# Late attentions of a four-layer gated block: mask terms added on TensorE in bfloat16, maximum and difference read from PSUM, products of the identity left out

## The chip, the cores and the metric

One Trainium2 chip, all eight of its cores. Each core runs the same program on its own eighth of the output rows (two groups of four batch rows; the first two layers are computed by every core for all 64 rows, see below). The metric is device time of the slowest core in microseconds (us). Engines are named as in the profile: PE is TensorE, PEld its weight loads, DVE is VectorE, ACT is ScalarE, POOL is GpSimd, SP issues DMA.

## The reference

A residual stream `x` (64 x 128 x 128, float32) passes four layers. Each adds a gated cross attention over a context of 77 tokens and then a gated feed-forward; every one starts with a normalisation of `x`. The change touches only the attentions of layers 2 and 3. Cut to what matters (16 heads of 8 columns):

```
# layer 2: scores, additive mask, softmax, then a second weighting of the probabilities
logits = einsum(q, k) / sqrt(dh);  neg = (1.0 - mask) * -1e9
attn = softmax(logits + neg) * group_prob
out = einsum(attn, v) @ wo + wo_b
# layer 3: where() puts -1e9 in place of a masked score
scores = where(mask == 0, -1e9, einsum(q, k) * scale)
out = einsum(softmax(scores), v) @ Wo.T + bo
x = x + tanh(g_xattn[l]) * out
```

The mask of layer 2 is given per query and key, that of layer 3 per key.

## The kernel before, in words

Layers 0 and 1 (to about 1670 us of the span) run over all groups of four batch rows. What follows, the class `Late`, handles only the core's own two groups A and B: attention 2, feed-forward 2 (routed, gated), attention 3, feed-forward 3 (routed). The order of work on each engine is written out by hand; there is no planner. Waits are on semaphores.

An attention handles a group in eight **halves** i = 0 to 7 (batch row i // 2, eight of 16 heads). For each half:

- `pe_scores`: two float32 products of 32 rows by 308 columns (four heads of 77 keys each) into two PSUM banks (line 783). Banks alternate between two pairs, so half n waits until half n-2 has been read.
- `dve_mask_scores`: VectorE adds (layer 2) or takes the minimum (layer 3) of the scores in PSUM and a float32 mask term into the buffer `sm` in SBUF (line 912).
- `dve_softmax`: maximum of `sm` (line 920), then `sm` minus maximum in place (line 922).
- `act_exps`: ScalarE, exponential in place (line 837). `dve_sums`: sum (927) and reciprocal (930).
- GpSimd: in layer 2 the product with the group weights (`pool_weight_probs`, 869), in both the product with the reciprocal (`pool_normalise`, 878).
- `pe_turn`: first six products of the identity with itself into a PSUM bank that the transposes then overwrite (line 792, `IDLE = 6`); they wait for nothing but that bank. Then it waits for the normalised half and does eight transposes (797). ScalarE copies them out in two pieces (844).
- `pe_attend`, once for two halves: 16 products with the values (809).

TensorE goes through scores(i+2), turn(i) and, for even i, attend. Into group A's halves are put the keys (757), values (762), transposed input (252) and queries (771) of group B; into group B's halves A's output product (817) and the start of the next feed-forward. VectorE goes through mask(i+2), sums(i+1), maximum and difference of (i+2), and between halves values (890), output (936), statistics and normalisation (225, 230, 244). The product of keys and head mask is GpSimd's (`pool_mask_keys`, 856). Into late halves GpSimd has subtractions that split feed-forward weights: lines 1401 and 1402 after the first half of layer 2, line 2414 four times at the end of layer 3.

The functions that the change touches:

## Time and profile before

| what | us |
|---|---|
| median of three runs | 2037.93 (2034.54 to 2137.22) |
| the profiled execution | 2035.95 |
| its slowest core (3), first to last instruction | 2034.0 |
| spans of all eight cores | 2017.2 to 2034.0 |
| attention 2, first to last maximum | 1678.1 to 1752.8 |
| attention 3, first to last maximum | 1837.5 to 1907.9 |

All times are of that one profiled execution on core 3. Times in rows count from the start of the span. The three execution times differ mostly by the third one, which lies 5% above the others.

### The profile page before, as it was taken

The page shows a single profiled execution, that of the slowest core. Times are in us where ns is not written, and L with a number is a line of the kernel's source. Part 1 is how long each engine was busy: PE and PEld are TensorE (multiplying, and loading weights), DVE is VectorE, ACT ScalarE, POOL GpSimd, SP SyncE. Part 2 cuts the span into 40 slices and gives each one's busy share as a digit, 9 for nine tenths or more (in the row PEclk, how much of TensorE's full clock was granted, in tenths as well). Part 3 has the DMA queues.
Part 4 walks back from the last instruction along what each step waited for, and adds up shares of the span by engine and source line. Part 5 has one row for each costly group of instructions (what it writes and reads, how often), then busy time and mean ns, then how long its engine had stood idle before and what let it go on. Part 6 is the DMA issues. An engine that isn't in the chain of part 4 may idle for free.

```text
span 2034.0 us, 48817 instructions; the slowest of 8 cores (2017.2 to 2034.0 us)
## 1 busy us (share of the span) xinstructions
PE 1874.5 (92%) x19894; PEld 1464.1 (72%) x19894; DVE 1345.6 (66%) x3611; ACT 1109.7 (55%) x1661; POOL 648.2 (32%) x654
## 2 busy tenths in 40 slices
PE   5999999959999999799999999999998878768899
PEld 3666666748888888577777777777776346556798
DVE  3777777556665663667777766676775688647753
ACT  2555555433434442577777777777775653423421
POOL 3222222105555554323333333333332116434400
PEclk9999999869999999899999999999999898988999
DMA  7000000025445542000000000000000000121000
GB/s 208 9 9 9 9 9 9 3 66 122 90 85 106 105 86 48 7 5 5 5 5 5 8 5 5 5 5 5 2 1 1 21 25 1 43 84 42 2 2 11
DMA packets 32165, 64.59 MB, mean 32 GB/s; under 512 B 5369, under 2 KB 10088, under 8 KB 31176
## 3 DMA queue, kind: packets, MB, share of 16 engines
q1 hardware_dynamic: 30848, 61.11, 12.5%
q8 instruction: 159, 2.61, 0.5%
q10 hardware_dynamic: 1096, 0.37, 0.1%
q14 instruction: 62, 0.51, 0.1%
HBM read 60.39 MB, written 1.08 MB: 30 GB/s over the span
## 4 chain that ended last, share of the span: by engine, by line
PE 64%; DVE 7%; issue 4%; ACT 2%; POOL 1%; DMA 1%; DVEq 0%; SPq 0%; POOLq 0%; ACTq 0%
PE psum L1090 7%; PE psum L1560 6%; PE psum L1512 5%; PE psum L1514 4%; PE psum L1513 4%; PE psum L1068 3%; PE psum L1070 3%; PE psum L1069 3%; PE psum L1526 3%; PE psum L1541 3%; PE psum L1586 3%; PE psum L2382 3%; PE psum L1550 3%; PE psum L2138 3%; PE psum L1593 2%
## 5 line engine op out<-in xcount | busy, mean ns | idle before, releaser
L1817 POOL TENSOR_TENSOR sb_arena<-sb_arena 128x1024 f32<-128x1024 f32 x64 | 122.0, 1906 | 440.7 <-DVE sb_arena L1901 440.7
L1173 POOL TENSOR_TENSOR sb_arena<-sb_arena 128x512 f32<-128x512 f32 x128 | 165.1, 1300 | 175.3 <-DVE sb_arena L1283 121.0
L1889 DVE TENSOR_REDUCE sb_arena<-sb_arena 77x16 f32<-77x1024 f32 (+1 forms) x128 | 154.2, 1205 | 70.0 <-ACT sb_arena L1678 49.7
L1283 DVE TENSOR_TENSOR sb_arena<-sb_arena,psum 128x512 f32<-128x512 f32 x144 | 97.6, 685 | 142.4 <-PE psum L1070 90.6
L1512 PE MATMUL psum<-sb_rounded 128*77 128x512 f32 (+1 forms) x384 | 182.3, 475 | 3.9 <-DVE sb_rounded L1882 3.9
L541 ACT ACTIVATE sb_arena<-psum 77x1024 f32<-77x1024 f32 x128 | 130.8, 1023 | 92.2 <-PE psum L428 92.2
L1146 ACT ACTIVATE sb_arena<-psum 128x512 f32<-128x512 f32 x144 | 86.2, 598 | 167.8 <-PE psum L1070 164.7
L1090 PEld LDWEIGHTS psum<-sb_f_down,sb_arena 128*128 128x128 f32 x1152 | 150.2, 192 | 17.2 <-POOL sb_arena L1173 6.5
L1090 PE MATMUL psum<-sb_f_down,sb_arena 128*128 128x128 f32 x1152 | 153.0, 276 | 3.1 <-POOL sb_arena L1173 3.0
L236 POOL TENSOR_TENSOR sb_ln_ve<-sb_ln_mom,sb_eps 128x4 f32<-128x4 f32 x72 | 20.5, 284 | 424.6 <-DVE sb_ln_mom L230 424.6
L1513 PE MATMUL psum<-sb_rounded 128*77 128x512 f32 (+1 forms) x384 | 151.8, 395 | 0.0
L1514 PE MATMUL psum<-sb_rounded 128*77 128x512 f32 (+1 forms) x384 | 151.8, 395 | 0.0
L1068 PE MATMUL psum<-sb_rounded 128*128 128x512 f32 x320 | 141.7, 443 | 0.0
L1560 PEld LDWEIGHTS psum<-sb_arena 128*128 128x128 f32 x1024 | 121.4, 191 | 14.2 <-issue 10.4
L1070 PE MATMUL psum<-sb_rounded 128*128 128x512 f32 x320 | 127.9, 400 | 0.0
L1560 PE MATMUL psum<-sb_arena 128*128 128x128 f32 x1024 | 126.7, 277 | 1.2 <-ACT sb_arena L1700 1.2
L1069 PE MATMUL psum<-sb_rounded 128*128 128x512 f32 x320 | 127.3, 398 | 0.0
L626 DVE TENSOR_REDUCE sb_arena<-psum 128x8 f32<-128x616 f32 x128 | 101.3, 792 | 32.0 <-PE psum L408 32.0
L408 PE MATMUL psum<-sb_arena 32*128 32x308 f32 x512 | 103.7, 480 | 5.4 <-DVE sb_arena L626 5.4
L244 DVE TENSOR_SCALAR sb_arena<-sb_x,sb_ln_mom,sb_ln_rstd 128x128 f32<-128x128 f32 x228 | 89.2, 452 | 14.9 <-POOL sb_ln_rstd L238 14.9
L1909 DVE TENSOR_TENSOR sb_arena<-psum,sb_arena 77x1024 f32<-77x1024 f32 x64 | 78.1, 1221 | 24.6 <-PE psum L1514 19.6
L1512 PEld LDWEIGHTS psum<-sb_rounded 128*77 128x77 f32 (+1 forms) x384 | 61.5, 160 | 40.8 <-issue 19.4
(315 smaller groups left out, 4570.1 us busy)
## 6 DMA issues: line engine op xcount, KB each, us to landing
sb_arena<-f_spread SPq DMA_DIRECT2D x32, 1024.0 KB
sb_arena<-in_ctx_T_dram SPq DMA_DIRECT2D x16, 154.0 KB, 2.2
sb_arena<-in_ctx_tok_dram SPq DMA_DIRECT2D x16, 154.0 KB
sb_x<-in_x_dram SPq DMA_DIRECT2D x2, 1216.0 KB, 17.0
sb_x_wide<-f_spread SPq DMA_DIRECT2D x1, 2048.0 KB
sb_arena<-f_spread SPq DMA_DIRECT2D x1, 2048.0 KB
sb_x_wide<-in_f_w_dram SPq DMA_DIRECT2D x1, 2048.0 KB, 15.7
sb_x<-in_f_w_dram SPq DMA_DIRECT2D x4, 512.0 KB, 6.9
```

Source lines behind the costliest of these rows:

```text
L541: act.activation(a.pT[m % 2][:, 2 * hf:2 * hf + 2, :], k.psum[0:S, a.ST[2 * hf]:a.ST[2 * hf] + 2, :], ACT.Exp).then_inc(s["exp"], 1)
L1068: pe.matmul(out, high, f.xh[g.u], start=True, stop=False)
L1069: pe.matmul(out, high, f.xl[g.u], start=False, stop=False)
L1070: return pe.matmul(out, low, f.xh[g.u], start=False, stop=True)
L1090: last = pe.matmul(k.bank(f.Y)[:, t * P:(t + 1) * P], f.h[c % f.ring][:, t * P:(t + 1) * P], w.down[:, c, :], start=(c == 0 and t == 0), s ...
L1173: pool.tensor_tensor(f.h[c % f.ring], f.prod[c % 2], f.spread[g.u][:, c, :], ALU.mult).then_inc(s["h"], 1)
L1512: pe.matmul(bank, high[:, own], w_high[:, cols], start=True, stop=False)
L1513: pe.matmul(bank, high[:, own], w_low[:, cols], start=False, stop=False)
L1514: last = pe.matmul(bank, low[:, own], w_high[:, cols], start=False, stop=True)
L1560: last = pe.matmul(k.bank(f.O)[:, b * P:(b + 1) * P], f.qts[:, p, :], f.ms[:, p, :], start=(p == 0), stop=(p == f.pairs - 1))
L1817: pool.tensor_tensor(q, q, f.inv[1].unsqueeze(2).broadcast_to([P, HEADS, f.hd]), ALU.mult).then_inc(s["qn"], 1)
L1889: dve.tensor_reduce(f.ss[j][0:n], f.sq[j][0:n].rearrange("p (h d) -> p h d", h=HEADS), AX, ALU.add).then_inc(s["ss" + e], 1)
```

## The change

The mask terms of both layers become bfloat16 (`mb`, 0 or -998244352, which bfloat16 holds exactly). After its two score products TensorE adds, into the same two banks, the bfloat16 identity times the mask term (a row of 77 keys, repeated for four heads). VectorE takes the maximum straight from PSUM and subtracts straight from PSUM into `sm`; its mask instruction is gone. The scores' banks come free with the difference (`sub`), where before it was with the mask instruction (`biased`). In layer 3 the sum would not replace a masked score, so GpSimd multiplies the keys of each group by a 0/1 mask once (in place, 128 x 308) before the head masks. The six products of the identity in `pe_turn`, and the wait on the bank ahead of them, are gone. The arena of SBUF grows from 21600 to 22240 words.

```diff
@@ -701,7 +700,7 @@
 
 
     SC, PT, MISC, PV = (0, 2), (4, 5), 6, 7
-    IDLE = 6
+    TERMS = 3
 
     def __init__(a, k):
         a.k = k
...
@@ -724,11 +723,12 @@
         a.yt = k.cut(T, P)
         words = k.OWN * T * S
         a.cT = late.dead(words)
-        a.mf, a.mi, a.gp = {}, {}, {}
+        a.mi, a.mb, a.gp = {}, {}, {}
         for stage in ("attn2", "attn3"):
             v = late.dead(words)
-            a.mf[stage] = v.rearrange("p (b s) -> p b s", s=S)
+            a.keep = v.rearrange("p (b s) -> p b s", s=S)
             a.mi[stage] = v.bitcast(I32).rearrange("p (b s) -> p b s", s=S)
+            a.mb[stage] = k.cut(k.OWN * T, S, dt=BF16)
         a.gp["attn2"] = late.dead(words).rearrange("p (b s) -> p b s", s=S)
         a.attT = late.dead(TILE)
 
...
@@ -777,19 +777,22 @@
             pe.wait_ge(s["qT"], w.G0 + g.n + 1)
         if hf == 0:
             pe.wait_ge(s["KM"], (w.G0 + g.n) * T + b + 1)
-        wait(pe, s["biased"], n - 1)
+        wait(pe, s["sub"], n - 1)
+        if i == 0 and g.n == 0:
+            pe.wait_ge(s["mask"], a.TERMS)
         for r in range(2):
             p0 = (2 * hf + r) * ROWS
-            last = pe.matmul(k.bank(a.SC[hf] + r)[:, 0:HPR * S], a.qT[g.u][p0:p0 + ROWS, b * P:(b + 1) * P],
-                             a.KM[g.u][p0:p0 + ROWS, b, :, :], start=True, stop=True)
+            pe.matmul(k.bank(a.SC[hf] + r)[:, 0:HPR * S], a.qT[g.u][p0:p0 + ROWS, b * P:(b + 1) * P],
+                      a.KM[g.u][p0:p0 + ROWS, b, :, :], start=True, stop=False, skip_group_check=True)
+        for r in range(2):
+            last = pe.matmul(k.bank(a.SC[hf] + r)[:, 0:HPR * S].rearrange("p (j s) -> p j s", j=HPR), k.ident_b[:],
+                             a.mb[w.stage][:, g.n * T + b, :].unsqueeze(1).broadcast_to([P, HPR, S]),
+                             start=False, stop=True, skip_group_check=True)
         last.then_inc(s["scores"], 1)
 
     def pe_turn(a, pe, w, g, i):
         k, s, n = a.k, a.s, a.half(w, g, i)
         src = a.pg[i % 2] if w.fside else a.sm[i % 4]
-        wait(pe, s["pT"], 2 * n - 1)
-        for _ in range(a.IDLE):
-            pe.matmul(k.bank(a.PT[0])[:, 0:P], k.ident[:], k.ident[:], start=True, stop=True)
         pe.wait_ge(s["norm"], n + 1)
         for q in range(2):
             wait(pe, s["pT"], 2 * n - 1 + q)
...
@@ -853,6 +856,10 @@
     def pool_mask_keys(a, pool, w, g, t):
         k, s = a.k, a.s
         pool.wait_ge(s["kT"], w.G0 + g.n + 1)
+        if t == 0 and not w.fside:
+            pool.wait_ge(s["mask"], a.TERMS + g.n)
+            pool.tensor_tensor(a.kT[g.u], a.kT[g.u], a.keep[:, g.n * T:(g.n + 1) * T, :], ALU.mult).then_inc(s["mask"], 1)
+            pool.wait_ge(s["mask"], a.TERMS + g.n + 1)
         pool.tensor_tensor(a.KM[g.u][:, t, :, :], a.kT[g.u][:, t, :].unsqueeze(1).broadcast_to([P, HPR, S]),
                            k.headmask[:].unsqueeze(2).broadcast_to([P, HPR, S]), ALU.mult).then_inc(s["KM"], 1)
 
...
@@ -894,32 +901,23 @@
     def dve_mask_terms(a, dve):
         s, first, second = a.s, "attn2", "attn3"
         dve.wait_ge(a.side_in[0], 32)
-        dve.tensor_scalar(a.mf[first], a.mi[first], -NEG, NEG, ALU.mult, ALU.add).then_inc(s["mask"], 1)
+        dve.tensor_scalar(a.mb[first], a.mi[first], -NEG, NEG, ALU.mult, ALU.add).then_inc(s["mask"], 1)
         dve.wait_ge(a.side_in[1], 16)
-        dve.tensor_scalar(a.mf[second], a.mi[second], 0.0, BIG, ALU.not_equal, ALU.mult).then_inc(s["mask"], 1)
+        dve.tensor_scalar(a.keep, a.mi[second], 0.0, None, ALU.not_equal).then_inc(s["mask"], 1)
         dve.wait_ge(s["mask"], 2)
-        dve.tensor_scalar(a.mf[second], a.mf[second], NEG, None, ALU.add).then_inc(s["mask"], 1)
-
-    def dve_mask_scores(a, dve, w, g, i):
+        dve.tensor_scalar(a.mb[second], a.keep, -NEG, NEG, ALU.mult, ALU.add).then_inc(s["mask"], 1)
+
+    def dve_softmax(a, dve, w, g, i):
         s, n, hf = a.s, a.half(w, g, i), i % 2
+        sm, mx = a.sm[i % 4].rearrange("p (r j) s -> p r j s", r=2), a.mx[hf].rearrange("p (r j) -> p r j", r=2)
         dve.wait_ge(s["scores"], n + 1)
-        if i == 0 and g.n == 0:
-            dve.wait_ge(s["mask"], 3)
+        dve.tensor_reduce(mx, a.banks(hf), AX, ALU.max).then_inc(s["max"], 1)
         if w.fside:
             wait(dve, s["pg"], g.n * 8 + i - 3)
         else:
             wait(dve, s["turned"], 2 * (n - 3))
-        dve.tensor_tensor(a.sm[i % 4].rearrange("p (r j) s -> p r j s", r=2), a.banks(hf),
-                          a.mf[w.stage][:, g.n * T + i // 2, :].unsqueeze(1).unsqueeze(1).broadcast_to([P, 2, HPR, S]),
-                          w.bias).then_inc(s["biased"], 1)
-
-    def dve_softmax(a, dve, w, g, i):
-        s, n, hf = a.s, a.half(w, g, i), i % 2
-        sm, mx = a.sm[i % 4], a.mx[hf]
-        dve.wait_ge(s["biased"], n + 1)
-        dve.tensor_reduce(mx, sm, AX, ALU.max).then_inc(s["max"], 1)
         dve.wait_ge(s["max"], n + 1)
-        dve.tensor_tensor(sm, sm, mx.unsqueeze(2).broadcast_to([P, HALF, S]), ALU.subtract).then_inc(s["sub"], 1)
+        dve.tensor_tensor(sm, a.banks(hf), mx.unsqueeze(3).broadcast_to([P, 2, HPR, S]), ALU.subtract).then_inc(s["sub"], 1)
 
     def dve_sums(a, dve, w, g, i):
         s, n, hf = a.s, a.half(w, g, i), i % 2
...
```

TensorE in the order of the program, in group A of the first late attention: from a scores product to the one two halves later. Line numbers of the changed kernel are a little higher (785 the scores, 788 the mask term, 800 the transposes, 812 the products with values).

```order
L771 MATMUL psum<-sb_arena,sb_a_wq 128x512
L783 MATMUL psum<-sb_arena 128x308 x2
L792 MATMUL psum<-sb_ident 128x128 x6
L797 MATMUL psum<-sb_ident,sb_arena 77x128 x8
L783 MATMUL psum<-sb_arena 128x308 x2
L792 MATMUL psum<-sb_ident 128x128 x6
L797 MATMUL psum<-sb_ident,sb_arena 77x128 x8
L809 MATMUL psum<-sb_arena 32x128 x16
L783 MATMUL psum<-sb_arena 128x308 x2
```

and in the changed kernel from the same point:

```order
L771 MATMUL psum<-sb_arena,sb_a_wq 128x512
L785 MATMUL psum<-sb_arena 128x308 x2
L788 MATMUL psum<-sb_arena,sb_ident_b 128x308 x2
L800 MATMUL psum<-sb_ident,sb_arena 77x128 x8
L785 MATMUL psum<-sb_arena 128x308 x2
L788 MATMUL psum<-sb_arena,sb_ident_b 128x308 x2
L800 MATMUL psum<-sb_ident,sb_arena 77x128 x8
L812 MATMUL psum<-sb_arena 32x128 x16
L785 MATMUL psum<-sb_arena 128x308 x2
L788 MATMUL psum<-sb_arena,sb_ident_b 128x308 x2
```

Six products went from each half and two of 308 columns with the bfloat16 identity came, ahead of the transposes.

VectorE in the same stretch, two halves from a mask instruction (912), with sums (927), reciprocal (930), maximum (920), difference (922):

```order
L912 TENSOR_TENSOR sb_arena<-psum,sb_x 128x616
L927 TENSOR_REDUCE sb_arena<-sb_arena 128x8
L930 RECIPROCAL sb_arena<-sb_arena 128x8
L920 TENSOR_REDUCE sb_arena<-sb_arena 128x8
L922 TENSOR_TENSOR sb_arena<-sb_arena 128x616
L912 TENSOR_TENSOR sb_arena<-psum,sb_x 128x616
L927 TENSOR_REDUCE sb_arena<-sb_arena 128x8
L930 RECIPROCAL sb_arena<-sb_arena 128x8
L920 TENSOR_REDUCE sb_arena<-sb_arena 128x8
L922 TENSOR_TENSOR sb_arena<-sb_arena 128x616
```

and now, from a maximum (914), with difference (920), sums (925) and reciprocal (928):

```order
L914 TENSOR_REDUCE sb_arena<-psum 128x8
L920 TENSOR_TENSOR sb_arena<-psum,sb_arena 128x616
L925 TENSOR_REDUCE sb_arena<-sb_arena 128x8
L928 RECIPROCAL sb_arena<-sb_arena 128x8
L914 TENSOR_REDUCE sb_arena<-psum 128x8
L920 TENSOR_TENSOR sb_arena<-psum,sb_arena 128x616
L925 TENSOR_REDUCE sb_arena<-sb_arena 128x8
L928 RECIPROCAL sb_arena<-sb_arena 128x8
```

Five instructions for a half became four; the maximum and the difference have `psum` as their source.

## Rows read from the trace of the kernel before

**Rows 1.** Stretches of both late attentions (windows): PE, PEld, DVE, ACT, POOL busy, clock

```profile
1678.10:1752.80 74.70, 63.90 (x565) 50.69 (x566) 61.33 (x93) 29.84 (x49) 49.72 (x38) 0.87 0.01 1
1837.50:1907.90 70.40, 61.98 (x580) 49.36 (x579) 62.54 (x112) 31.54 (x51) 29.23 (x26) 0.93 0.09 31
```

**Rows 2.** The chain of waits in the second one: start us, us, engine, line

```profile
1873.78 1.27 DVE sb_arena L922
1875.07 0.72 ACT sb_arena L837
1875.81 0.81 DVE sb_arena L927
...
1876.84 0.67 DVE sb_arena L920
```

**Rows 3.** The chain ahead of that, halves that TensorE bounds

```profile
1863.80 0.88 DVE sb_arena L890 x4
1864.73 0.66 PE psum L252 x4
1865.38 0.72 PE psum L783 x4
1866.10 1.54 PE psum L792 x12
1867.64 0.87 PE psum L797 x8
1868.51 1.01 PE psum L809 x32
1869.52 1.06 PE psum L771 x2
```

**Rows 4.** One GpSimd and one VectorE instruction in order of time

```profile
1678.90 0.80 DVE L922 TENSOR_TENSOR sb_arena<-sb_arena 128x616 f32<-128x616 f32 x1
...
1873.16 1.22 POOL L878 TENSOR_TENSOR sb_arena<-sb_arena 128x616 f32<-128x616 f32 x1 [2.76 <-DVE sb_arena L930]
```

**Rows 5.** Single lines: count, ns min/median/max, first and last start, form

```profile
L912 DVE TENSOR_TENSOR sb_arena<-psum,sb_x x32: 748/790/801, 1677.2 to 1906.2; 128x616 f32<-128x616 f32 x32
...
L626 DVE TENSOR_REDUCE sb_arena<-psum x128: 768/790/801, 26.4 to 410.6; 128x8 f32<-128x616 f32 x128
...
L415 PE MATMUL psum<-sb_ident_b,sb_arena x64: 216/229/287, 33.4 to 412.1; 128*128 128x128 bf16 x64
```

**Rows 6.** VectorE in order of time: six of the 32 maxima

```profile
1685.08 0.74 DVE L920 TENSOR_REDUCE sb_arena<-sb_arena 128x8 f32<-128x616 f32 x1
...
1712.61 0.74 DVE L920 TENSOR_REDUCE sb_arena<-sb_arena 128x8 f32<-128x616 f32 x1
...
1752.81 0.74 DVE L920 TENSOR_REDUCE sb_arena<-sb_arena 128x8 f32<-128x616 f32 x1
...
1845.63 0.74 DVE L920 TENSOR_REDUCE sb_arena<-sb_arena 128x8 f32<-128x616 f32 x1
...
1873.00 0.74 DVE L920 TENSOR_REDUCE sb_arena<-sb_arena 128x8 f32<-128x616 f32 x1
...
1907.88 0.74 DVE L920 TENSOR_REDUCE sb_arena<-sb_arena 128x8 f32<-128x616 f32 x1
```

**Rows 7.** In order of time, where GpSimd splits weights

```profile
1723.34 2.91 POOL L1402 TENSOR_TENSOR sb_rounded<-sb_x_wide,sb_rounded 128x1024 fp32r<-128x1024 f32 x1
...
1727.48 1.78 PE L797 MATMUL psum<-sb_ident,sb_arena 128*77 128x128 f32 x8 [4.65 <-POOL sb_arena L878]
```

**Rows 8.** The clock in two stretches of 4 us (columns as in Rows 1)

```profile
1688.00:1692.00 4.00, 4.00 (x19) 3.78 (x18) 3.59 (x5) 0.20 (x1) 2.60 (x2) 0.50 0.00 0
1916.00:1920.00 4.00, 1.24 (x3) 0.72 (x3) 3.85 (x14) 1.19 (x3) 2.65 (x2) 0.86 0.00 0
```

**Rows 9.** The chain at the first attention's start, at the half clock

```profile
1686.96 1.33 PE psum L783 x4
...
1691.15 1.71 PE psum L797 x8
```

More of the change, by code:

```diff
@@ L36 @@
 EPS = 1e-5
-NEG = -1e9
-BIG = 3e38
+NEG = -998244352.0
 MAGIC = 1.5 * 2.0 ** 23
@@ L94 @@
 class Core:
-    ARENA = 21600
+    ARENA = 22240
     ROUNDED = 4 * TILE + 2 * 4096
@@ L2590, in pe @@
         n = a.half(w2, B, 0)
-        pe.wait_ge(s["biased"], n + 7)
+        pe.wait_ge(s["sub"], n + 7)
         pe.wait_ge(f.s["high_w"], 4)
@@ L2594, in pe @@
         a.pe_attend(pe, w2, B, T - 1)
-        pe.wait_ge(s["biased"], n + 8)
+        pe.wait_ge(s["sub"], n + 8)
         f.pe_up(pe, A, 1)
@@ L2640, in pe @@
         pe.wait_ge(e.s["w1_l"], e.PIECES)
-        pe.wait_ge(s["biased"], n + 7)
+        pe.wait_ge(s["sub"], n + 7)
         e.pe_up(pe, A, 0)
@@ L2644, in pe @@
         e.pe_up(pe, A, 1)
-        pe.wait_ge(s["biased"], n + 8)
+        pe.wait_ge(s["sub"], n + 8)
         pe.wait_ge(s["pT"], 2 * (n + 8))
@@ L2848, in first_half @@
                 ahead = (A, i + 2) if i < 6 else (B, i - 6)
-                a.dve_mask_scores(dve, w, *ahead)
                 a.dve_sums(dve, w, *((A, i + 1) if i < 7 else (B, 0)))
@@ L2860, in second_half @@
             for i in range(8):
-                if i < 6:
-                    a.dve_mask_scores(dve, w, B, i + 2)
                 if i < 7:
@@ L2896, in dve @@
         for i in range(2):
-            a.dve_mask_scores(dve, w2, A, i)
             a.dve_softmax(dve, w2, A, i)
@@ L2926, in dve @@
         for i in range(2):
-            a.dve_mask_scores(dve, w3, A, i)
             a.dve_softmax(dve, w3, A, i)
```

## The prediction

> **What bounds the kernel now.** I read three views: the busy time by stretch, the chain of waits through both late attentions, and VectorE's and TensorE's instructions in order of time. The change touches 74.7 us of attention 2 and 70.4 us of attention 3, 145.1 us of a span of 2034 [rows 1]; the feed-forwards between and behind them start from the attentions' results, so what an attention gains passes to the end. In both stretches TensorE and VectorE look nearly equally full (63.9 and 61.3 us, 62.0 and 62.5 us), and GpSimd is at 49.7 us in the first and 29.2 in the second [rows 1]. The chain tells them apart. In the quiet halves of attention 3 it runs round one loop: subtract 1.27, exponential 0.72, sum 0.81, reciprocal, maximum 0.67 up to the next subtract; from 1873.78 to the end of that maximum are 3.73 us, with the issue between them 3.76 a half [rows 2]. VectorE's mask instruction is not in it: it runs while ScalarE takes the exponential. In group A's halves, where TensorE has extra products, the chain runs over TensorE instead and holds the six idle products whole: 1.54 us [rows 3].
>
> **The change part by part.** "Half" is a step of the loop; there are 16 in each attention, and n(A2), n(A7), n(B7) are the maxima of group A's third and eighth half and of B's eighth.
>
> *The idle products.* They free 1.54 us of a half [rows 3]; at the half clock 2.9, by the ratio 1.9 at which scores and transposes grow (1.33 to 0.72, 1.71 to 0.87 [rows 3, 9]). Three of them are on the chain between n(A2) and n(A7) in each attention, one of these at the half clock: 2.9 + 2 x 1.5 = 5.9 us. Those later are partly beside VectorE.
>
> *Mask terms on TensorE.* No row shows a bfloat16 product of 308 columns. Bounds: a float32 scores product of 308 columns leaves four records in 0.72 us for two products, 0.18 each [rows 3], and is no cheaper than one bfloat16 pass: 0.36 for the pair. Above, the nearest bfloat16 row is 0.229 us for 128 columns with its whole latency; by columns 0.55 each, 1.1 for two [rows 5]. Below, nothing for the second, which overlaps: 0.18. I take 0.36, since the row has the same count of columns, and twice that at the half clock. The bank that comes free with the difference and not with the mask instruction costs nothing: scores(i+2) stand in TensorE's queue behind turn(i-1), which needs a sum taken after difference(i).
>
> *VectorE.* The mask instruction, 0.79 us [rows 5], leaves 32 times. Beside the exponential it is worth nothing in the loop. It is worth its time where VectorE or the scores were last: three of them ahead of n(A2), and twice more between n(A2) and n(A7), where the chain waits for scores, then mask, then sum: 2 x 0.7. The maximum moves to PSUM: 0.790 against 0.742 us [rows 5, 6], +0.05. The difference from PSUM has no row. The mask instruction is of its kind, one operand in PSUM and one in SBUF, 0.79 at the median and never over 0.801 [rows 5]; the difference from SBUF takes 0.80 where GpSimd is idle and 1.27 where GpSimd's normalising, 1873.16 to 1874.38, lies over its start [rows 4, 2]. So I take 0.80, as the mask instruction shows in the same stretches with GpSimd busy, and 1.27 as the other bound. The loop's new period is 3.76 - 0.47 + 0.05 = 3.34 us; it gains 0.42, not the 0.8 of the removed instruction, because the sum still waits for the exponential with the next maximum queued behind it on VectorE.
> The Trainium skill's page "VectorE: DVE Perf Modes", section on the TRN2 errata, has a fixed cost of 120 cycles for a source in PSUM against 58 in SBUF, 65 ns an instruction; two moved instructions in 32 halves would by that lose 4 us. The rows show 48 ns for the maximum and none for the two-operand form (790 against 799 undisturbed), 1.5 us in all, and the sum goes by them.
>
> *GpSimd.* Twice one product of 128 x 308 for layer 3's keys, about 0.6 us each by columns, as the normalising of 616 columns takes 1.22 [rows 4]. A's stands in feed-forward 2, ahead of the head masks; B's in a quiet half. Between 0 and 0.8 us on the path; I take 0.4. The mask terms' preparation keeps its three instructions on VectorE, long before use. No DMA moves.
>
> *The sum*, by stretches, with times of the maxima from [rows 6]:
> - Up to n(A2): three mask instructions out, 2.3; a shorter difference, 0.45; a bfloat16 pair at the half clock in, 0.7. 2.0 us in attention 2, 1.9 in attention 3.
> - n(A2) to n(A7), before 27.5 and 27.4 us. Out: 5.9 idle, 1.4 mask, 0.45 difference; in: four pairs, two of them at the half clock, with the maxima's 0.05, 1.6. That is 6.1 us each. Its last two halves as a check from [rows 3]: maximum 0.83, difference 0.80, values 0.88, transposed input 0.66, scores 1.08, turn 0.87, attend 1.01, queries 1.06, scores 1.08 make 8.3 us, for 11.2 before. TensorE, not the loop (6.7), still bounds there.
> - n(A7) to n(B7), before 40.2 and 34.9 us. Eight halves of 3.34 make 26.7. Attention 2 adds the weight split of GpSimd, whose 5.3 us (2.35 and 2.91 [rows 7]) hold back the normalising of B's first half and leave TensorE idle (4.65 us before [rows 7]): +4.9, since some of it finds slack; and output, statistics and normalisation on VectorE, partly in the loop's new idle time: +1.6, chosen between 0 and the 3 or so that they take alone: 33.2, 7.0 less. Attention 3 adds 0.9 for output and statistics (same way) and 3.0 for the normalisation, held up by a weight split of the length of the other, 2.91 [rows 7]: 30.6, 4.3 less.
> - The last difference of each: 0.4 each, 0.8.
> 2.0 + 1.9 + 12.2 + 7.0 + 4.3 + 0.8 - 0.4 = 27.8 us. The end of attention 3 moves with it: GpSimd's last four splits start as the sums come.
>
> From this I take off 2.8 us for the clock. Both attentions begin at the half clock, and it rose only while TensorE was full, at 0.50 still in 1688 to 1692 with 4.00 of 4 us busy [rows 8]; with the idle products gone the rise may come some halves later, and the pause at the weight split starts from a less busy TensorE. 25 us net. From the profiled execution's 2035.95 that is 2011; the median of the runs shown lies 2 us higher, so 2011 to 2013, and I write 2012.
>
> **The rivals.**
> *The clock falls in part.* For it: the idle products were a third of TensorE's work in a half (1.54 beside 0.72, 0.87 and half of 1.01), and the clock fell to 0.86 where TensorE did 1.24 of 4 us [rows 8]. Against: new work of 1.08 + 0.87 + 0.5 = 2.5 in 3.34 us, with the extras over 75% busy, and at the half clock TensorE would be full and rise again. If half of both attentions runs at the half clock: the warm sum is 145.1 - 27 = 118, the all-cold one below 156, mean 137, gain 8: about 2029. Chance 0.18.
> *Transposes do not hold the clock up.* TensorE's other work in a half is 1.08 and half of 1.01, 1.6 of 3.34 us, where the idle products made it 2.8 before. Then the clock would be half wherever no extra products lie, some three quarters of both attentions: 118 + 0.75 x 38 = 146.5, gain none, 2037. For it only that the idle products stand exactly there; against it no row, as none shows transposes alone. Chance 0.06. The Trainium skill's page "TensorE: Matmul & The Clock Gate", Part 4 on transposes, says that the full clock does not engage for them.
> *The clock stays half all through: slower.* Turn 1.71 and scores 1.33 [rows 9] with 0.72 for the pair: 14 turns 24.0, 15 times 2.05 30.8, seven attends at 2.0 14, keys, values, input, queries and output twice 4.6, 9.2: 78 us an attention, 156 for 145.1 before: +11, about 2047. It decides from where TensorE's work in a half exceeds 3.34 us and the clock does not answer to it. Chance 0.04.
> *The difference is held up by GpSimd from PSUM too.* Its second operand, the maximum, is in SBUF. Then 0.47 is lost in about 20 halves, 9 us: gain 16, 2021. The mask instruction's 0.801 speaks against it. Chance 0.06.
> *More than I sum:* the weight split and the normalisation meet less work and the clock rises sooner, gain 33 to 42, 1998. Chance 0.06.
>
> **How the numbers follow.** My forecast 0.60. Its own range, from the bfloat16 pair (0.18 to 1.1; at 1.1 some ten pairs on TensorE's chain cost 7 us more), GpSimd's product and the clock's rise, is 2003 to 2021. With the partial clock and the held-up difference it is 2001 to 2031, which leaves out the slower case and part of the ends. The verdict of 2%, about what a measurement of this kernel tells from no change, is 41 us: faster by more needs nearly all of what waits in both attentions: 0.03. Slower by more has no case that reaches it: 0.01. Within it 0.96.
>
> **What would show it.** No instruction of the identity products and TensorE's busy time 50 us lower or so; the difference at 0.80 us also beside GpSimd; a period of 3.3 to 3.4 us between maxima in attention 3's quiet halves, with VectorE idle some 0.75 us ahead of each sum, released by the exponential; n(A2) to n(A7) at 21 us; a granted clock at or above 0.87 and 0.93. The prediction is wrong if the clock in the two stretches lies below 0.8, if differences take 1.2 us, or if the scores come late for the maximum in group B's halves.

## The result

The changed kernel takes 2015.7 us at the median, the kernel before 2041.1 us beside it on the same chip; the ratio is 0.988, 95% interval 0.985 to 0.991. By the ratio that is some 25 us faster, and less than the 2% asked of a verdict. The forecast was 25 us off the profiled execution and a time of 2012. The profiled execution took 2009.84 us (before: 2035.95), and its slowest core is 7, no longer 3. (All ratios here are of undisturbed runs alone: in some executions of every kernel one half of the chip runs at a lower clock and is some per cent later.)

The page of the changed kernel; PEclk is the clock in tenths over 40 slices:

```profile
span 2008.0 us, 48149 instructions; the slowest of 8 cores (1994.7 to 2008.0 us)
...
PE 1851.2 (92%) x19574; PEld 1431.9 (71%) x19574; DVE 1305.3 (65%) x3579; ACT 1110.8 (55%) x1661; POOL 644.4 (32%) x656
...
PEclk9999999979999999899999999999999797788899
```

Busy times say little about where the time came from. The stretches do. Medians over the eight cores, in us, from the maxima of each core as in [rows 6] (A0 is the first half of group A, B7 the last of B):

| | A0–A2 | A2–A7 | A7–B7 | between | A0–A2 | A2–A7 | A7–B7 | to the end |
|---|---|---|---|---|---|---|---|---|
| | attention 2 | | | | attention 3 | | | |
| before | 7.0 | 27.6 | 41.7 | 80.8 | 8.2 | 26.5 | 34.9 | 126.1 |
| changed | 5.3 | 20.8 | 35.7 | 81.2 | 6.7 | 20.6 | 29.6 | 125.9 |

All of the gain lies in the two attentions, 145.6 to 118.8 us from A0 to B7 (each core's sum, median); what is between and behind them is as it was. The same six maxima on core 7, VectorE in order of time (start us, us):

```profile
1684.39 0.75 DVE L914 TENSOR_REDUCE sb_arena<-psum 128x8 f32<-128x616 f32 x1
...
1705.28 0.80 DVE L914 TENSOR_REDUCE sb_arena<-psum 128x8 f32<-128x616 f32 x1 [0.52 <-PE psum L788]
...
1741.03 0.74 DVE L914 TENSOR_REDUCE sb_arena<-psum 128x8 f32<-128x616 f32 x1
...
1831.96 0.75 DVE L914 TENSOR_REDUCE sb_arena<-psum 128x8 f32<-128x616 f32 x1
...
1852.48 0.80 DVE L914 TENSOR_REDUCE sb_arena<-psum 128x8 f32<-128x616 f32 x1 [0.52 <-PE psum L788]
...
1882.09 0.75 DVE L914 TENSOR_REDUCE sb_arena<-psum 128x8 f32<-128x616 f32 x1
```

A2 to A7 is 20.89 and 20.52 us (27.53 and 27.37 before), A7 to B7 35.75 and 29.61. The windows of both attentions, and under them pieces of 4 us inside the first one (columns as in [rows 1]):

```profile
1679.10:1741.00 61.90, 50.57 (x422) 33.48 (x422) 42.89 (x78) 29.74 (x49) 46.90 (x38) 0.78 0.00 1
1825.30:1882.10 56.80, 45.49 (x437) 30.55 (x435) 46.21 (x98) 31.38 (x52) 28.39 (x27) 0.94 0.11 38
1716.00:1720.00 4.00, 1.52 (x7) 1.53 (x8) 1.11 (x2) 0.29 (x1) 3.92 (x4) 0.50 0.00 0
1736.00:1740.00 4.00, 4.00 (x37) 2.68 (x30) 3.83 (x6) 1.30 (x3) 3.54 (x3) 0.53 0.00 0
```

VectorE fell from 61.3 and 62.5 us busy to 42.9 and 46.2. TensorE fell from 125.9 to 96.1 over both, by less than the 49 us of its idle products: the mask pairs came, and its clock in the first fell from 0.87 to 0.78, so that the same work lasts longer there. The core shown has one of the lower clocks there; the median over the eight is 0.81. The chain in a quiet half of attention 3, answering to [rows 2]:

```profile
1856.76 0.81 DVE sb_arena L920
...
1857.60 0.73 ACT sb_arena L840
...
1858.35 0.81 DVE sb_arena L925
...
1859.17 0.20 DVE sb_arena L928
1859.38 0.68 DVE sb_arena L914
```

The difference is 0.81 in place of 1.27, the rest is as before, and a turn of the loop takes 3.38 to 3.39 us (1856.76 to 1860.15; before 3.76). In group A's halves, answering to [rows 3]:

```profile
1845.81 0.80 DVE sb_arena L897 x4
...
1846.65 0.66 PE psum L251 x4
1847.31 0.72 PE psum L785 x4
1848.02 0.38 PE psum L788 x2
1848.40 0.87 PE psum L800 x8
1849.28 1.01 PE psum L812 x32
1850.29 1.05 PE psum L771 x2
1851.34 0.72 PE psum L785 x4
...
1852.48 0.81 DVE sb_arena L914
```

The 1.54 us of identity products are gone, the mask pair of line 788 has come with 0.38, and the chain goes from the scores and their pair straight to the maximum.

### The profile page after: what moved, and what is told of

It is laid out like the page before. It is cut to its first block, busy times and chain, and to the rows that moved or that the text cites. A ratio compares the mean times of both kernels' runs of the same rounds, so it can differ in the third digit from the quotient of the medians.

```text
span 2008.0 us, 48149 instructions; the slowest of 8 cores (1994.7 to 2008.0 us)
## 1 busy us (share of the span) xinstructions
PE 1851.2 (92%) x19574; PEld 1431.9 (71%) x19574; DVE 1305.3 (65%) x3579; ACT 1110.8 (55%) x1661; POOL 644.4 (32%) x656
## 3 DMA queue, kind: packets, MB, share of 16 engines
HBM read 60.39 MB, written 1.08 MB: 31 GB/s over the span
## 4 chain that ended last, share of the span: by engine, by line
PE 66%; DVE 5%; issue 3%; ACT 2%; POOL 2%; DMA 1%; DVEq 0%; SPq 0%; POOLq 0%; ACTq 0%
PE psum L1088 7%; PE psum L1558 6%; PE psum L1510 5%; PE psum L1512 4%; PE psum L1511 4%; PE psum L1066 3%; PE psum L1068 3%; PE psum L1067 3%; PE psum L1524 3%; PE psum L1539 3%; PE psum L1584 3%; PE psum L2380 3%; PE psum L2136 3%; PE psum L1548 3%; PE psum L1591 3%
```

## The experiments

Two accounts stood against each other. The one of the prediction: in group A's halves TensorE bounds, and the idle products are the larger part of the gain, 5.9 us in A2 to A7 of each attention. The other: the gain is in the mask terms' move, and the idle products were nearly free. Ratios are against the kernel before, timed in the same series, with 95% intervals; stretches are medians over the cores.

**The changed kernel with the idle products back.**

```diff
+    IDLE = 6
...
         src = a.pg[i % 2] if w.fside else a.sm[i % 4]
+        wait(pe, s["pT"], 2 * n - 1)
+        for _ in range(a.IDLE):
+            pe.matmul(k.bank(a.PT[0])[:, 0:P], k.ident[:], k.ident[:], start=True, stop=True)
```

> The changed kernel with the six identity products of each half put back in front of the transposes, nothing else. Theory (the products were work on TensorE's own chain): a quiet half then needs 1.10 + 1.54 + 0.87 + 0.50 = 4.0 us of TensorE and no longer the 3.38 us of VectorE's loop, and group A's halves get 1.5 us each; some 11 to 13 us for each attention, 22 to 26 in all, so that nearly the whole gain is gone: ratio to before 0.996 to 1.002. Rival (they only held the clock up, and time is lost now to a lower clock): the clock in both stretches comes back from 0.78 and 0.94 to 0.9 and more, and the time stays within 5 us of the changed kernel, ratio 0.986 to 0.991.

0.991 (0.989 to 0.993). Both attentions together take 126.1 us: 7.4 more than in the changed kernel, and 19.4 less than before. A2 to A7 is 21.7 and 22.4. More than half of the 7.4 us lies in the quiet halves of attention 3, whose A7 to B7 is 33.7 for 29.6. Core 3, five steps of it:

```profile
1856.42:1875.86 19.44, 19.44 (x228) 15.79 (x226) 12.91 (x22) 11.90 (x19) 7.35 (x6) 1.00 0.01 2
```

TensorE is full there at the full clock, on this core as on the other seven, and the steps are 3.4 to 4.5 us, 3.9 in the mean, where they are 3.38 without the products. VectorE's loop got shorter than TensorE's work with the products in it: of the 5.3 us that attention 3 gains from A7 to B7, moving the mask terms brings 1.2, and the rest comes only once the products are gone too. This is the overrun that the expectation named; its sum of 22 to 26 us for both attentions was three times too large, and its ratio, 0.996 or more, did not come.

With the products in place the clock over the whole run is 0.971 (changed 0.960, before 0.966, medians over the cores), and 2.3 us come back between the attentions (78.9 for 81.2), 0.6 behind them. So by the trace the products cost the changed kernel some 4.5 us (the intervals of the two ratios still overlap), and the other part of the change holds most of the gain even with them.

**The kernel before with the idle products taken out, alone.**

```diff
-    IDLE = 6
+    IDLE = 0
```

> The kernel before without the six identity products (the mask instruction stays on VectorE). Theory: TensorE-bound halves get shorter, the quiet loop stays at 3.76 us; two halves of group A that took 11.2 us take 8.9 (8.3 less the mask products 0.76 plus twice the mask instruction 0.7), about 5.5 us for each group A, 1 to 3 more in attention 2's group B: 11 to 14 us, ratio 0.993 to 0.9945. Rival (the other half of the change brings all): 0 to 4 us, ratio 0.998 to 1.000. Rival (clock falls without them and takes it back): ratio 1.00 or over with a clock under 0.75 in the attentions.

> The kernel before without the identity products once more, for its trace. Theory (the clock gives the products' time back): both attentions together within 4 us of the 145.6 of before, with halves of group A at the half clock (transposes of a half 1.7 us where they take 0.87) in one or both; quiet halves of attention 3 at 3.76 as before. Rival (the clock holds and time is lost elsewhere): A2 to A7 at 22 us, and the gap or the tail longer by 10.

1.002 (1.001 to 1.003): no gain at all, where 11 to 14 us were expected. The second run is the same kernel, profiled once more; the rows are from it. Both attentions take 151.1 us, 5.5 more than before; A2 to A7 grows from 27.6 and 26.5 to 29.7 and 30.3. Core 0's windows of both attentions, and TensorE in the middle of the first:

```profile
1678.50:1751.00 72.50, 58.62 (x383) 40.01 (x383) 54.76 (x84) 29.40 (x48) 46.48 (x36) 0.57 0.00 1
1836.00:1906.00 70.00, 60.32 (x385) 40.94 (x386) 56.99 (x101) 30.95 (x49) 28.97 (x26) 0.55 0.04 14
```

```profile
1698.28 1.99 PE L797 MATMUL psum<-sb_ident,sb_arena 128*77 128x128 f32 x8
1700.20 1.94 PE L809 MATMUL psum<-sb_arena 77*32 77x128 f32 x32
1702.06 2.08 PE L771 MATMUL psum<-sb_arena,sb_a_wq 128*128 128x512 f32 x2
1704.07 1.39 PE L783 MATMUL psum<-sb_arena 32*128 32x308 f32 x4
```

TensorE gives up 1.5 us of work a half and falls to its half clock (0.57 to 0.68 over attention 2 on the eight cores, before 0.85 to 0.87), where transposes, values, queries and scores take 1.99, 1.94, 2.08 and 1.39 us. In the same view of the kernel before, at the full clock, they take 1.04, 1.08, 1.12 and 0.79. Three steps of 7.0 to 7.1 us follow each other there, for 5.2 to 6.0 before. What was freed is spent on a slow clock. The mean clock of the run is 0.941.

**The order of VectorE's queue alone.** In the kernel before, the mask instruction of half i+2 is moved behind the sum of i+1.

```diff
                 ahead = (A, i + 2) if i < 6 else (B, i - 6)
-                a.dve_mask_scores(dve, w, *ahead)
                 a.dve_sums(dve, w, *((A, i + 1) if i < 7 else (B, 0)))
+                a.dve_mask_scores(dve, w, *ahead)
                 a.dve_softmax(dve, w, *ahead)
...
             for i in range(8):
-                if i < 6:
-                    a.dve_mask_scores(dve, w, B, i + 2)
                 if i < 7:
...
                 if i < 6:
+                    a.dve_mask_scores(dve, w, B, i + 2)
                     a.dve_softmax(dve, w, B, i + 2)
```

> The kernel before with VectorE's sum and reciprocal of half i+1 ahead of the mask instruction of half i+2. Theory (in the kernel before the sum stood behind a mask instruction that waited for the scores, 1.0 us on TensorE-bound steps, while in quiet halves the mask instruction lay beside the exponential for nothing): steps of group A shrink by about 0.8 to 1.0 us each where TensorE bounds, 27.5 to 24 or 25 us from A2 to A7, and the quiet steps grow from 3.76 to 4.5 us; the two nearly cancel, ratio 0.998 to 1.003. Rival (the place in VectorE's order does not matter in group A): A2 to A7 stays at 27.5, the quiet steps grow, ratio 1.004 to 1.006.

0.998 (0.996 to 1.001), but A2 to A7 falls, 27.6 to 26.2 and 26.5 to 24.9, with mask instruction and idle products both in place; the quiet halves pay for it with steps of 4.15 us for 3.76. One of these, core 3, VectorE:

```profile
1863.19 0.80 DVE L927 TENSOR_REDUCE sb_arena<-sb_arena 128x8 f32<-128x616 f32 x1 [0.78 <-ACT sb_arena L837]
...
1864.14 0.76 DVE L912 TENSOR_TENSOR sb_arena<-psum,sb_x 128x616 f32<-128x616 f32 x1
1864.93 0.80 DVE L920 TENSOR_REDUCE sb_arena<-sb_arena 128x8 f32<-128x616 f32 x1
1865.76 0.80 DVE L922 TENSOR_TENSOR sb_arena<-sb_arena 128x616 f32<-128x616 f32 x1
```

The mask instruction now lies in the loop (+0.76) instead of beside the exponential, but the difference starts later, when GpSimd's normalising is over, and takes 0.80, not 1.27. That is the net 0.39. So before, the order cost in group A and paid in B; the change gets both.

**The mask pair on TensorE.** The changed kernel without its bfloat16 products; the mask is then left out of the scores.

```diff
-            pe.matmul(k.bank(a.SC[hf] + r)[:, 0:HPR * S], a.qT[g.u][p0:p0 + ROWS, b * P:(b + 1) * P],
-                      a.KM[g.u][p0:p0 + ROWS, b, :, :], start=True, stop=False, skip_group_check=True)
-        for r in range(2):
-            last = pe.matmul(k.bank(a.SC[hf] + r)[:, 0:HPR * S].rearrange("p (j s) -> p j s", j=HPR), k.ident_b[:],
-                             a.mb[w.stage][:, g.n * T + b, :].unsqueeze(1).broadcast_to([P, HPR, S]),
-                             start=False, stop=True, skip_group_check=True)
+            last = pe.matmul(k.bank(a.SC[hf] + r)[:, 0:HPR * S], a.qT[g.u][p0:p0 + ROWS, b * P:(b + 1) * P],
+                             a.KM[g.u][p0:p0 + ROWS, b, :, :], start=True, stop=True)
```

> The changed kernel without the two bfloat16 mask products of each half; the mask is left out of the computation. Theory: 0.38 us in each of the ten or so halves that TensorE bounds (0.63 at the half clock) and nothing in the quiet ones: 4 to 6 us less than the changed kernel, ratio to before 0.985 to 0.986. Rival (the pair is hidden or overlaps the scores): within 1 us of the changed kernel, 0.988. A period of 3.38 us in the quiet halves of attention 3 stays in both.

0.991 (0.987 to 0.995), no faster than with them. A2 to A7 of attention 3 is 19.4 us for 20.6 (a pair in each of its five steps: 0.24 each, under the pair's own 0.38), but that of attention 2 is 23.9 for 20.8, and A7 to B7 of attention 3 is 31.2 for 29.6. Core 0, which took 27.4 in the first of these, one window there:

```profile
1702.00:1706.00 4.00, 4.00 (x36) 1.89 (x34) 1.09 (x3) 1.30 (x3) 2.42 (x3) 0.50 0.00 0
```

TensorE is full, at the half clock. The pair's price is 0.38 us at the full clock, and here it is paid back by the clock.

**The next maximum ahead of the sum on VectorE.** In the changed kernel VectorE waits 0.78 us for the exponential with the next maximum queued behind the sum. Here the maximum of i+2 goes ahead of the sum of i+1.

```diff
                 ahead = (A, i + 2) if i < 6 else (B, i - 6)
+                a.dve_maximum(dve, w, *ahead)
                 a.dve_sums(dve, w, *((A, i + 1) if i < 7 else (B, 0)))
-                a.dve_softmax(dve, w, *ahead)
+                a.dve_difference(dve, w, *ahead)
```

> The changed kernel with VectorE's maximum of half i+2 issued ahead of the sum of half i+1, so that it lies beside the exponential. Theory (the loop exponential, sum, reciprocal, maximum, difference bounds the quiet halves, and the maximum is queued behind a sum that waits): the loop becomes difference 0.80, exponential 0.75, sum and reciprocal 0.95 = 2.5 us; then VectorE's own 2.6 us or TensorE's 2.5 decides, 2.6 to 2.9 a half for the quiet ones of attention 3 where 3.38 was; 3 to 5 us less for each attention, 6 to 9 in all, ratio 0.983 to 0.986. Rival (TensorE or GpSimd bounds the quiet halves just behind the loop): the period stays over 3.2 us, under 2 us gained, ratio 0.987 to 0.989.

0.992 (0.989 to 0.994). Core 0 in the quiet halves of attention 3, three maxima:

```profile
1864.99 0.80 DVE L914 TENSOR_REDUCE sb_arena<-psum 128x8 f32<-128x616 f32 x1 [0.57 <-PE psum L788]
...
1867.32 0.80 DVE L914 TENSOR_REDUCE sb_arena<-psum 128x8 f32<-128x616 f32 x1
...
1871.31 0.80 DVE L914 TENSOR_REDUCE sb_arena<-psum 128x8 f32<-128x616 f32 x1 [1.42 <-PE psum L788]
```

The loop can run in 2.33 us where nothing else holds it, but the next step takes 3.99, with VectorE waiting for scores. And the maximum that waits for scores now stands ahead of the sum: A2 to A7 is 24.8 us in both attentions (20.8 and 20.6). Core 0, one window in attention 2:

```profile
1704.00:1708.00 4.00, 4.00 (x17) 2.54 (x16) 2.38 (x4) 1.87 (x4) 1.22 (x1) 0.50 0.00 0
```

TensorE is full at the half clock there too. The first stretch gains 0.9 in each attention, the last 1.2 in attention 3, and the middle ones lose 8. The order that cost before costs here again.

**Idle products of another kind.** Twelve transposes of the identity a half instead of six products.

```diff
+        count = 12
...
+        for _ in range(count):
+            pe.transpose(k.bank(a.PT[0])[:, 0:P], k.ident[:], k.ident[:])
```

> As the kernel with all six products of the identity back in each half, but with twelve transposes of the identity in their place, of about the same time (0.11 us each against 0.22 to 0.26). The rule that transposes do not engage the full clock: clock as in the changed kernel or lower, 0.96 and below, A2 to A7 over 24 us with halves at the half clock, ratio 0.995 or over. Rival (a transpose holds the clock as a product does): mean clock 0.97, A2 to A7 about 21.7 us, ratio 0.990 to 0.992 as with the products.

0.991 (0.988 to 0.995), beside 0.991 with products. Core 2, both attentions:

```profile
1676.60:1739.80 63.20, 60.65 (x592) 47.43 (x593) 42.71 (x79) 28.18 (x49) 47.05 (x38) 0.95 0.01 2
1819.70:1881.50 61.80, 59.28 (x605) 47.19 (x604) 46.03 (x98) 30.38 (x52) 28.42 (x27) 1.00 0.11 36
```

Transposes hold the clock as the products do: 0.95 and 1.00 over the two attentions on most cores of both kernels. In attention 2, where the changed kernel has 0.78 to 0.84 on all cores but one, that is their doing.

**Idle products at chosen halves only.** `IDLE` becomes a table: in the first run group A's first two halves, B's first (12 or 18) and B's last three, of both attentions; the second run adds the order of maximum ahead of sum to it; the third keeps only B's halves of attention 2.

```diff
+    IDLE = {("attn2", 0, 0): 6, ("attn2", 0, 1): 6, ("attn2", 1, 0): 18, ("attn2", 1, 5): 6, ("attn2", 1, 6): 6,
+            ("attn2", 1, 7): 6, ("attn3", 0, 0): 12, ("attn3", 0, 1): 6, ("attn3", 1, 5): 6, ("attn3", 1, 6): 6,
+            ("attn3", 1, 7): 6}
```

> The changed kernel with identity products only where TensorE waits anyway: the first two halves of each attention, attention 2's B0 during GpSimd's weight split (18 of them), and B5 to B7. Theory after the first runs (the changed kernel gives back part of its gain through the clock: late rise at the start, a fall in the split's pause and at the end, which reaches into the feed-forward): attention stretches 3 to 6 us shorter, gap and tail 2 us shorter as with all products back, ratio to before 0.982 to 0.986, mean clock 0.965 or more. Rival (the products delay whatever stands behind them as much as the clock gives): 0.987 to 0.990.

> The same products in the kernel with the maximum ahead of the sum. Theory (that kernel lost its shorter loop, 2.33 us in single halves, to the half clock in group A, 4 to 7 us a half): with the clock up early, group A takes 19 to 20 us from A2 to A7 where it took 23 to 26, and the whole is 3 to 6 us under the changed kernel with the same products: ratio 0.979 to 0.983. Rival (the middle of group A has no such products and the clock falls there all the same): A2 to A7 stays over 22 us on most cores, ratio 0.986 or over.

> The changed kernel with identity products in attention 2's group B alone: 18 in B0, beside GpSimd's weight split, 6 each in B5 to B7. Theory (the clock falls in the split's pause and again at the end, and products there stand beside waits): A7 to B7 of attention 2 at 32.9 us as with the eleven places filled, for 35.7; attention 3 as changed (29.6 for the 31.5 that B5 to B7 cost there); 3 us less than the changed kernel, ratio lower by 0.0015, both stretches together 114 to 117. Rival: the products push the clock's state of later halves about at random and the stretches vary by core by more than 3 us, so that no difference is seen.

0.989 (0.983 to 0.996), 0.990 (0.986 to 0.994) and 0.985 (0.982 to 0.988); the first two were expected at 0.982 to 0.986 and 0.979 to 0.983. In the first, A7 to B7 of attention 2 falls from 35.7 to 32.9 us, that of attention 3 grows from 29.6 to 31.5: in B's last halves of attention 3 the products only cost. In the second, A2 to A7 is 25.4 in both attentions, as with the moved maximum alone. The third keeps the 2.7 us in attention 2 (33.1) and does not pay in attention 3, but its A2 to A7, where nothing was changed, took 20.6 to 20.9 us on cores 0 to 3 and 23.9 to 24.1 on cores 4 to 7.

**GpSimd's weight split in two places.** As the third, with ten products instead of 18, and half of the split (2.34 us), with ScalarE's copy ahead of it, moved to an earlier point of GpSimd's queue, ahead of A's first weighting.

```diff
         a.pool_mask_keys(pool, w2, A, 3)
+        pool_low_gate(f, pool)
         a.pool_weight_probs(pool, w2, A, 0)
```

> The same with 10 products in B0, and half of GpSimd's weight split (2.35 us) moved ahead of its first product of attention 2, where GpSimd is idle for 5 us. Theory (B2 to B3 takes 7.86 us because two splits, 5.3 us, stand ahead of the normalising of B0): that step falls to 5.0 to 5.6, another 1 to 2 us, ratio lower than the changed kernel's by 0.002 to 0.0025. Rival (the early split delays the first weighting of the probabilities): A0 to A2 and A3 grow by what the step loses.

0.986 (0.983 to 0.990). TensorE at the split, first in the changed kernel (core 7), then here (core 0):

```profile
1718.48 1.99 PE L800 MATMUL psum<-sb_ident,sb_arena 128*77 128x128 f32 x8 [5.75 <-POOL sb_arena L885]
```

```profile
1716.72 1.10 PE L806 MATMUL psum<-sb_ident,sb_arena 128*77 128x128 f32 x8 [1.14 <-POOL sb_arena L891]
```

The pause shrinks from 5.75 to 1.14 us and the transposes behind it run near the full clock (1.04 in this view). A7 to B7 of attention 2 takes 30.7 us, 5.0 less than in the changed kernel; but its A2 to A7, where nothing was changed, took 23.8 to 23.9 us on cores 4 to 7, and the slowest core is one of these.

**The changed kernel itself, timed beside the last three.**

> The changed kernel again, beside the three that follow. Both theories: ratio to before 0.985 to 0.991; both attentions 117 to 121 us on most cores, single cores up to 126 where a half of group A falls to the half clock.

0.987 (0.985 to 0.989). The runs with idle products in attention 2's B (0.985) and with the split apart (0.986) have intervals that overlap it. The 5 us that the trace shows for the latter are not seen in the time, so no version here is shown to beat the changed kernel.

## Why the prediction came out as it did

**The total: close, in part by luck.** 25 us were forecast and 26.1 measured between the profiled executions, but several terms missed and nearly cancel. One is a slip of the working: four pairs, two of them at the half clock, are 2 x 0.36 + 2 x 0.72 = 2.2 us, not the 1.6 that the sum for A2 to A7 has. Put right, it forecasts 5.5 us there in place of 6.1, and 24 in all. The others follow.

**Where the gain is: held.** It was put wholly into the two attentions, with nothing between or behind, and all of it is there.

**The loop: held.** 3.34 was forecast, 3.38 is measured, and VectorE waits 0.78 us for the exponential ahead of the sum. The difference takes 0.80 beside GpSimd too. These are line 920's count and ns, minimum, median and maximum, and line 914's:

```profile
L920 DVE TENSOR_TENSOR sb_arena<-psum,sb_arena x32: 798/800/801, 1679.9 to 1882.9; 128x616 f32<-128x616 f32 x32
```

```profile
L914 DVE TENSOR_REDUCE sb_arena<-psum x32: 745/748/801, 1679.1 to 1882.1; 128x8 f32<-128x616 f32 x32
```

So the rival in which GpSimd still holds up the difference is out. The maximum costs hardly more from PSUM (748 ns at the median against 742 from SBUF), where 48 ns were put in. The Trainium skill's page "VectorE: DVE Perf Modes", section on the TRN2 errata, would have it some 65 ns longer for each of the two instructions, an estimate from its cycles. These rows do not agree: 6 ns for the maximum, none for the difference.

**The mask pair: held.** 0.36 was taken within 0.18 to 1.1; 0.38 to 0.40 is measured.

**Up to A2: held. A7 to B7: right in direction, off in size.** Forecast −2.0 and −1.9, measured −1.7 and −1.5 (7.01 to 5.33 and 8.15 to 6.70, core 3 to core 7). Then −7.0 and −4.3, measured on the same two cores −4.5 (40.2 to 35.75) and −5.3 (34.9 to 29.6). Over the cores' medians attention 2 gives −5.9 (41.7 to 35.7). It gave less than summed for two reasons. The pause at the split grew, from 4.65 us [rows 7] to 5.75, and what follows it ran at the half clock (1.99 us for the transposes above, 1.78 before). And its last two steps, with statistics and normalisation, are 3.85 and 5.59 us, 2.7 over two turns of the loop, where 1.6 was put. Attention 3 gave more: its normalisation, put at 3.0 us over the loop, cost 2.2 (the last step is 5.58 for 3.38).

**A2 to A7: the total held, its items did not.** −6.1 in each was forecast; −6.7 and −6.0 are the medians. But the items were 5.9 for the idle products and 1.4 + 0.45 − 1.6 = 0.25 for all else. The run with the products back shows how it divides: with them, A2 to A7 is already 5.9 and 4.1 us shorter than before; taking them out brings 0.9 and 1.9 more. On core 3 in attention 3 the last two of the five steps take 11.15 us before, 9.71 with the products back and 8.37 changed, the first three 16.22, 11.93 and 12.17. So in this stretch the products were worth 1.3 us once, late, and nothing early, where the list had them three times. Where the prediction gave them no item, in the quiet halves, taking them out is worth 4.1 us in attention 3: with VectorE's shorter loop TensorE would be the bound there. Two things were wrong in the step.

The first: something of the mask instruction's removal was missing from the list. VectorE works its queue in order. Before, core 3, VectorE in attention 3:

```profile
1871.34 0.80 DVE L912 TENSOR_TENSOR sb_arena<-psum,sb_x 128x616 f32<-128x616 f32 x1 [1.51 <-PE psum L783]
1872.06 0.78 DVE L927 TENSOR_REDUCE sb_arena<-sb_arena 128x8 f32<-128x616 f32 x1
1872.88 0.20 DVE L930 RECIPROCAL sb_arena<-sb_arena 128x8 f32<-128x8 f32 x1
1873.00 0.74 DVE L920 TENSOR_REDUCE sb_arena<-sb_arena 128x8 f32<-128x616 f32 x1
```

The mask instruction of half i+2 waits 1.51 us for scores, and the sum and the reciprocal of half i+1, some 1.0 us, whose exponential is long done, stand behind it; the normalising and TensorE's transposes stand behind them. In the changed kernel (core 7) the sum has passed before the scores come:

```profile
1850.93 0.79 DVE L925 TENSOR_REDUCE sb_arena<-sb_arena 128x8 f32<-128x616 f32 x1 [0.78 <-ACT sb_arena L840]
1851.75 0.20 DVE L928 RECIPROCAL sb_arena<-sb_arena 128x8 f32<-128x8 f32 x1
1852.48 0.80 DVE L914 TENSOR_REDUCE sb_arena<-psum 128x8 f32<-128x616 f32 x1 [0.52 <-PE psum L788]
```

The same happens with the idle products back. Moving the sum forward in the kernel before brings 1.3 and 1.7 us by the order alone; that is not all of the 5.9 and 4.1, and the rest, in which mask instruction and difference shorten the same chain, was not taken apart further. The check sum of the prediction for the last two halves, read off the rows as a chain, left out the sum and so had this in it: 8.3 forecast, 8.37 measured (4.33 and 4.04 on core 7). It was right where the list was not: in those two halves it held the products once, 1.5 of its 2.9 us, and the list had charged the rest to more products.

The second: the idle products' 1.54 us were taken as gone from the path because the chain held them whole. Taken out alone they bring nothing, and A2 to A7 grows, since TensorE falls to its half clock. What cost 1.54 us a half on the chain also gave a full clock to the 3 to 4 us beside it.

**The clock: right in sign; its size is not shown.** 2.8 us were taken off. A2 to A3 takes 4.8 and 4.7 us in the changed kernel and 4.0 with the products back: the rise that comes later, 0.8 us in each attention. The step over the split takes 8.77 us, and 5.58 with the products back. No run separates the clock's part of this from the rest, and 2.3 us more show between the attentions, where nothing was put. In attention 2, B's half behind the split and the stretch from some 1737 to 1752 run at half clock again (0.50 at 1716 to 1720, 0.53 at 1736 to 1740). The trace was to show the clock at or above 0.87 and 0.93; it shows 0.78 and 0.94. Below 0.8 was one of the signs by which the prediction called itself wrong, and on this core it came true in attention 2, though the time stayed within the range. So the rival in which the clock falls in part is true of attention 2. Its size was far off: it left a gain of 8 us, and 25 came; the products put back into attention 2's B bring 2.7 us there, and 5.0 with the split apart, whose share is not the clock's alone. On core 6 it went further, with a step of 7.22 us and A2 to A7 at 26.5; that core was not the last. TensorE's busy time was to fall by 50 us; by the page it fell 23.3 (1874.5 to 1851.2), since the 49 us of idle products were not set against the pairs that came (12 us) nor against the slower clock. That step was wrong.

**The rivals.** Half clock all through did not come. That transposes do not hold the clock is refuted by the run with idle transposes: 0.95 and 1.00 over both attentions. The Trainium skill's page "TensorE: Matmul & The Clock Gate", Part 4, says that the full clock does not engage for them; that run does not agree. GpSimd's key product, put at 0.6 us each, takes 0.84, and the time between the attentions is unchanged (81.2 for 80.8): it lies beside other work.

**What stays open.** On which core and half the clock falls: the untouched A2 to A7 of attention 2 took 20.6 us on some cores and 24 on others in one execution. Twice the four that took 24 were those of one die, whose clock over the run was the lower one (in the run with products in attention 2's B 0.948 to 0.956, the other die 0.959 to 0.963), so this may not be the kernel's doing. In the changed kernel's own profile it was core 6 alone.

## What to carry to other kernels

Work of no use on a chain is not worth its own length if it also keeps TensorE's clock up: time the removal alone, once in the old surroundings and once in the new; here it brought nothing in the one and, by the trace, 4.5 us in the other, where a shorter loop beside it had made TensorE the bound. When an instruction that waits is removed from an in-order queue, list what stood behind it and could have run; the order alone was worth 1.3 and 1.7 us a stretch here, as much as the 1.4 that the list had for the instruction. When a list of items and a chain read as a whole agree, compare them item by item before trusting either.

## What the runs showed of the hardware

- A two-operand VectorE instruction of 616 columns with one source in PSUM takes 0.80 us with GpSimd busy beside it; with both in SBUF it is 0.80 undisturbed and 1.27 where GpSimd's product lies over its start [rows 2, 4]. Moving a source to PSUM was worth 0.47 us.
- A pair of bfloat16 products of 308 columns added to scores in two banks takes TensorE 0.38 us at the full clock; leaving it out shortened the steps that hold it by 0.24 us.
- Three edits that took work from TensorE or made it wait led to longer times: idle products out (a step of 7.1 us for 6.0), mask pair out (A2 to A7 of attention 2, 23.9 for 20.8), maximum ahead (the same stretch, 24.8 for 20.8); in each a row shows the half clock with TensorE full.
- Twelve idle transposes a half hold TensorE's clock as six idle products do: 0.95 and 1.00 over the two attentions.
